# First normalisation and first gates of the feed-forward part placed in the last two attention slots

## The diff under test

The pair 0 of a layer is normalised inside the slot with ages 1 and 2 (`closing`) and the last slot (`ending`), and the three column blocks of its first sequence are computed in the last slot. Step 0 begins with the second sequence. The hidden layer uses the banks 4 to 7 instead of 2 to 5, the normalisation 2 and 3 instead of 1 and 7, the output 0 and 1 instead of 0 and 6; in the last slot the mixed values are transposed into banks 0 and 1 and the output projection writes bank 2. The shifted copy of pair 0 is made one slot earlier than the last slot with a new tile, that of pair 1 in the last slot. The wait of the next layer's first slot for the last state (`ffn_done`) goes to its second slot.

```diff
 # TensorE, slot
+                closing, ending = list(ages) == CLOSING, list(ages) == LAST
+                oT_at, y_at = (0, 2) if ending else (4, 4)
...
-                        pe.wait_ge(ffn_done, lay * B + B)
                     project(0, 0, 6, t, q_mm)
+                if closing:
+                    pe.wait_ge(v_made, at(T, 1, 2, 2))
+                    pe.wait_ge(rq_made, at(T, 1, 2, 2))
+                    for a in range(2):
+                        mean(lay, 0, a, 6 + a)
+                if ending:
+                    pe.wait_ge(ffw_in, FFW_IN * lay + FFW_IN)
+                    pe.wait_ge(hi1_made, lay + 1)
+                    pe.wait_ge(lo1_made, lay + 1)
+                    hidden(lay, 0, 0, 0)
                 if mix:
                     turn_weights(0)
...
+                if closing:
+                    for a in range(2):
+                        variance(lay, 0, a, 6)
+                if ending:
+                    pe.wait_ge(xn_made, 2 * lay * B + 3)
+                    hidden(lay, 0, 0, 1)
                 if score:
+                    if s == 0 and t == 1:
+                        pe.wait_ge(ffn_done, lay * B + B)
                     turn_k(0)
                 if mix:
                     turn_mixed(0)
+                if closing:
+                    for a in range(2):
+                        spread(lay, 0, a, 6 + a)
+                if mix:
                     turn_mixed(1)
+                if ending:
+                    hidden(lay, 0, 0, 2)
                 if score:
                     turn_k(1)
...
-                if list(ages) == [1, 2]:
-                    pe.wait_ge(v_made, at(T, 1, 2, 2))
-                    pe.wait_ge(rq_made, at(T, 1, 2, 2))
-                    for a in range(2):
-                        mean(lay, 0, a, 6 + a)
-                if list(ages) == [2]:
-                    for a in range(2):
-                        variance(lay, 0, a, 6)
 # TensorE, feed
-                    hidden(old, 0, 0)
-                    hidden(old, 0, 1)
-
-                    pe.wait_ge(fl_made, lay * B + old * 2 + 2)
-                    both(mean, (1, 7))
-                    hidden(old, 0, 2)
-                    hidden(old, 1, 0)
-                    both(variance, (1, 1))
-                    output(old, 0)
...
-                for a in range(2):
-                    spread(lay, 0, a, (1, 7)[a])
+                    if old == 0:
+                        hidden(lay, 0, 1, 0)
+                        pe.wait_ge(attn_done, lay * (B * TPS) + B * TPS + TPS)
+                        both(mean, new, (2, 3))
+                    else:
+                        hidden(lay, old, 0, 0)
+                        hidden(lay, old, 0, 1)
+                        pe.wait_ge(fl_made, lay * B + old * 2 + 2)
+                        both(mean, new, (2, 3))
+                        hidden(lay, old, 0, 2)
+                        hidden(lay, old, 1, 0)
+                    both(variance, new, (2, 2))
+                    output(lay, old, 0)
 # ScalarE, slot
+                if ending:
+                    shift(lay, 1)
...
                     act.wait_ge(y_mm, at(T, 3, 1, 1))
+                    if ending:
+                        gate(lay, 0, 0, 0)
                     for c in range(2):
                         act.wait_ge(ot_mm, at(T, 2, 2, c + 1))
-                        pairs(oT, c, 4 + c, oT_made)
+                        pairs(oT, c, (0 if ending else 4) + c, oT_made)
+                    if ending:
+                        gate(lay, 0, 0, 1)
+                        gate(lay, 0, 0, 2)
...
-                if list(ages) == [1, 2]:
+                if (s, t) == (B - 1, 2):
                     act.wait_ge(attn_done, lay * (B * TPS) + 2 * TPS + TPS)
                     shift(lay, 0)
 # VectorE, slot
+                if closing:
+                    dve.wait_ge(addq_made, at(T, 1, 1, 1))
+                    for a in range(2):
+                        center(lay, 0, a, 6 + a)
+                if ending:
+                    norm(lay, 0, 1, 7)
...
                     for c in range(2):
+                        if closing and c:
+                            deviations(lay, 0, 6)
                         dve.wait_ge(pv_mm, at(T, 2, 2, c + 1))
...
+                if closing:
+                    norm(lay, 0, 0, 6)
+                if ending:
+                    for j in range(2):
+                        hidden(lay, 0, 0, j)
                 if 2 in ages:
...
-                    dve.tensor_tensor(now, PS[:, 4, 0:P].unsqueeze(1), now, ALU.add).then_inc(attn_done, 1)
+                    dve.tensor_tensor(now, PS[:, 2 if ending else 4, 0:P].unsqueeze(1), now, ALU.add).then_inc(attn_done, 1)
+                if ending:
+                    hidden(lay, 0, 0, 2)
 # GpSimd: the squares of pair 0 (norm(0)) in the slot with ages 1 and 2
+                    if list(ages) == CLOSING:
+                        norm(0)
```

More of the change, by code:

```diff
@@ L1011, in attention @@
                 slot(lay, B, t, range(t + 1, 3))
+        CLOSING, LAST = [1, 2], [2]
         def at(T, back, n, i):
@@ L1176, in layer, with norm @@
             def layer(lay):
+                def norm(i):
+                    for a in range(2):
+                        pool.wait_ge(cen_made, lay * B + i * 2 + a + 3)
+                        pool.tensor_tensor(sqf[:, a, :], cen[:, a, :], cen[:, a, :], ALU.mult).then_inc(sqf_made, 1)
                 def slot(lay, s, t, ages):
@@ L1212, in layer @@
                 attention(pool, lay, slot)
-                def norm(i):
-                    for a in range(2):
-                        pool.wait_ge(cen_made, lay * B + i * 2 + a + 3)
-                        pool.tensor_tensor(sqf[:, a, :], cen[:, a, :], cen[:, a, :], ALU.mult).then_inc(sqf_made, 1)
                 def step(old, new):
@@ L1232, in step @@
                         split_rest(pool, lay + 1, 0, 0)
-                norm(0)
                 feed_forward(pool, step)
@@ L1318, in turn_mixed @@
                     pe.wait_ge(on_made, at(T, 2, 2, c + 1))
-                    turn(4 + c, lambda j: on[:, 4 * c + j, :, :].rearrange("p r d -> p (r d)"), ot_mm)
+                    turn(oT_at + c, lambda j: on[:, 4 * c + j, :, :].rearrange("p r d -> p (r d)"), ot_mm)
                 def mix_half(c):
@@ L1384, in slot @@
                     for pair in range(PAIRS):
-                        last = pe.matmul(PS[:, 4, 0:P], w_out[:, pair, :], oT[:, pair, :],
+                        last = pe.matmul(PS[:, y_at, 0:P], w_out[:, pair, :], oT[:, pair, :],
                                          start=(pair == 0), stop=(pair == PAIRS - 1))
@@ L1415, in spread @@
                 last.then_inc(rb_mm, 1)
-            def feed(lay):
[L1418 to L1436, removed]
-                def step(old, new):
[L1439 to L1442, removed]
-                    hidden(old, 0, 0)
-                    hidden(old, 0, 1)
-                    pe.wait_ge(fl_made, lay * B + old * 2 + 2)
-                    both(mean, (1, 7))
-                    hidden(old, 0, 2)
-                    hidden(old, 1, 0)
-                    both(variance, (1, 1))
-                    output(old, 0)
[L1453 to L1463, removed]
-                    spread(lay, 0, a, (1, 7)[a])
@@ new lines, in hidden @@
+            def hidden(lay, i, a, j):
+                U = lay * B + i * 2 + a
+                o, w = FC[j]
+                if j == 0:
+                    pe.wait_ge(fl_made, U + 1)
+                for k, (sem_read, done) in enumerate(((gel_made, g_mm), (h_made, a_mm))):
+                    bank = 4 + (6 * a + 2 * j + k) % 4
+                    pe.wait_ge(sem_read, 3 * U + j + 1)
+                    cols = slice(FF * (1 - k) + o, FF * (1 - k) + o + w)
+                    split_matmul(PS[0:w, bank, :], w1_hi[:, cols], w1_lo[:, cols], fh[:, a, :], fl[:, a, :]).then_inc(done, 1)
@@ new lines, in output, with both @@
+            def output(lay, i, a):
+                U = lay * B + i * 2 + a
+                pe.wait_ge(ffn_done, U + B - 1)
+                pe.wait_ge(h_made, 3 * U + 5)
+                for j, (o, w) in enumerate(FC):
+                    last = pe.matmul(PS[:, a, :], w2[0:w, j, :], hT[0:w, a, j, :], start=(j == 0), stop=(j == 2))
+                last.then_inc(y2_mm, 1)
+            def feed(lay):
+                def both(stage, new, banks):
+                    if new is not None:
+                        for a in range(2):
+                            stage(lay, new, a, banks[a])
+                def step(old, new):
+                    if old == 0:
[11 more added lines that the diff above has]
+                    output(lay, old, 0)
+                    hidden(lay, old, 1, 1)
+                    hidden(lay, old, 1, 2)
+                    both(spread, new, (2, 3))
+                    output(lay, old, 1)
@@ L1520, in square @@
                     act.activation(sq[:, i, 512 * c:512 * (c + 1)], PS[:, bank, :], ACT.Square).then_inc(done, 1)
```

(54 more changed lines are left out.)

## The computation

```python
def ffn_layer(x, g, bln, W1, b1, W2, b2):
    mu = x.mean(-1, keepdims=True)
    var = ((x - mu) ** 2).mean(-1, keepdims=True)
    xn = (x - mu) / jnp.sqrt(var + 1e-05) * g + bln
    hg = xn @ W1 + b1
    a, gate = jnp.split(hg, 2, -1)
    return a * jax.nn.gelu(gate, approximate=False) @ W2 + b2
for i in range(DEPTH):
    x = attn_layer(shift_tokens(x), Wqkv[i], q_scale[i], k_scale[i], Wo[i]) + x
    x = ffn_layer(shift_tokens(x), ln_g[i], ln_b[i], W1[i], b1[i], W2[i], b2[i]) + x
```

## The kernel as it stood

| What | Before |
| --- | --- |
| Median of 3 runs | 4059.28 us (4052.47 to 4059.62) |
| Profiled execution, its own time | 4060.79 us |
| Its span in the profile | 4059.0 us |
| TensorE matmul (PE) busy | 3744.3 us, 92% |
| VectorE (DVE) busy | 3281.2 us, 81% |
| GpSimd (POOL) busy | 2608.5 us, 64% |
| ScalarE (ACT) busy | 2183.8 us, 54% |
| Chain that ended last | PE 76%, DVE 6%, issue 3%, ACT 1% |
| Mean granted TensorE clock | 0.974 |

### One profiled run, no edit

The page is one execution under the profiler, slowest core; times in us unless marked ns, Lnnn a source line. Parts: engine busy times, 40 slices in busy tenths (PEclk is TensorE's granted clock), DMA queues, the critical chain, the costliest instruction groups (busy, mean ns, idle before and its releaser), DMA issues.

```text
span 4059.0 us, 166400 instructions
## 1 busy us (share of the span) xinstructions
PE 3744.3 (92%) x67712; PEld 2893.5 (71%) x67712; DVE 3281.2 (81%) x6968; ACT 2183.8 (54%) x3891; POOL 2608.5 (64%) x3038
## 2 busy tenths in 40 slices
PE   3999978999889999889999899998899998899998
PEld 2565657778668877667877677886688886687776
DVE  4666659999679999689987699996799996899876
ACT  1555545666446666446655356664466664466652
POOL 3545437888447877357876188884388873578761
PEclk9999989999999999899999999998999999999999
DMA  2000002222212222112222022222022221122220
GB/s 47 9 6 11 9 26 63 59 59 59 56 27 59 59 59 60 32 47 59 59 59 65 10 63 59 59 60 55 24 59 60 60 59 36 47 59 58 59 51 21
DMA packets 156831, 191.28 MB, mean 47 GB/s; under 512 B 56583, under 2 KB 78085, under 8 KB 156037
## 3 DMA queue, kind: packets, MB, share of 16 engines
q1 hardware_dynamic: 156036, 180.27, 17.6%
HBM read 22.61 MB, written 2.10 MB: 6 GB/s over the span
## 4 chain that ended last, share of the span: by engine, by line
PE 76%; DVE 6%; issue 3%; ACT 1%; POOL 0%; DVEq 0%; ACTq 0%; POOLq 0%
PE PS L1260 18%; PE PS L1246 9%; PE PS L1385 9%; PE PS L1284 8%; PE PS L1248 8%; PE PS L1247 8%; PE PS L1270 7%; PE PS L1435 3%; PE PS L1379 2%; PE PS L1413 1%; PE PS L1406 1%; PE PS L1401 1%; DVE ss L1669 1%; DVE t L1662 1%; DVE m L1674 1%
## 5 line engine op out<-in xcount | busy, mean ns | idle before, releaser
L1183 POOL TENSOR_TENSOR t<-t 128x1024 f32<-128x1024 f32 x384 | 908.1, 2372 | 289.8 <-DVE t L1664 289.4
L1484 ACT ACTIVATE va<-PS 128x512 f32<-128x512 f32 x384 | 230.2, 599 | 961.8 <-PE PS L1248 961.5
L1188 POOL TENSOR_TENSOR t<-t,rn 128x1024 f32<-128x1024 f32 x384 | 723.7, 1906 | 31.0 <-POOL rn L145 31.0
L1246 PE MATMUL PS<-w_hi,xh 128*128 128x512 f32 x1152 | 514.9, 447 | 34.8 <-DVE t L1664 16.0
L1662 DVE TENSOR_TENSOR t<-PS,rope 128x512 f32<-128x512 f32 x768 | 521.8, 679 | 20.3 <-ACT sq L1520 19.4
L1260 PE MATMUL PS<-constants,t 128*128 128x128 f32 x3072 | 449.1, 280 | 23.0 <-POOL t L1188 22.4
L1520 ACT ACTIVATE sq<-PS 128x512 f32<-128x512 f32 x768 | 455.9, 594 | 26.8 <-PE PS L1248 6.5
L1248 PE MATMUL PS<-w_lo,xh 128*128 128x512 f32 x1152 | 461.3, 400 | 0.4 <-issue 0.4
L1247 PE MATMUL PS<-w_hi,xl 128*128 128x512 f32 x1152 | 460.1, 399 | 0.0
L1669 DVE TENSOR_REDUCE ss<-sq 128x16 f32<-128x1024 f32 x384 | 448.0, 1207 | 0.0
L1260 PEld LDWEIGHTS PS<-constants,t 128*128 128x128 f32 x3072 | 356.6, 143 | 72.6 <-POOL t L1188 25.6
(11 more groups left out here) (171 smaller groups left out, 8135.3 us busy)
## 6 DMA issues: line engine op xcount, KB each, us to landing
vs<-va SPq DMA_DIRECT2D x768, 130.0 KB
vs<-va SPq DMA_DIRECT2D x768, 65.0 KB
t<-in_L_ffn_Wqkv SPq DMA_DIRECT2D x18, 512.0 KB, 5.6
w_out<-in_L_ffn_Wo SPq DMA_DIRECT2D x6, 512.0 KB, 4.1
a_normed<-in_L_attn_x SPq DMA_DIRECT2D x8, 256.0 KB, 4.7
a_xa<-a_normed SPq DMA_DIRECT2D x8, 256.0 KB, 3.2
a_xo<-in_L_attn_x SPq DMA_DIRECT2D x8, 256.0 KB, 3.0
out<-total SPq DMA_DIRECT2D x8, 256.0 KB, 3.5
```

Of the source, the lines that this page charges most:

```text
L1183: pool.tensor_tensor(mine[:, i, :], mine[:, i, :], t2[:, i, :], ALU.add).then_inc(done, 1)
L1188: pool.tensor_tensor(h, h, bc(rn[:, H * i:H * (i + 1)], 2, HB), ALU.mult).then_inc(done, 1)
L1246: pe.matmul(out, hi, w_hi, start=True, stop=False)
```

## Expected

TensorE, 92% busy and in order, was taken to bound the kernel. Per layer 15.4 - 6.3 - 1.8 - 1.1 = 6.2 us plus about 1 for the clock, 7.2 times six layers, 43 us: 4016 us, 8 in 10 between 3990 and 4042.

## Timing with the edit

The kernel now needs 1.5% less time.

The changed kernel took 4002.2 us (median of 4 runs, 3991.3 to 4007.05) beside 4059.45 us for the kernel before (4052.47 to 4073.14). The ratio is 0.9851, with a 95% interval of 0.9818 to 0.9884: some 60 us, or 10 us a layer.

A forecast was written before the change was run, and what follows sets the result against it.

The forecast's parts named there:

- 6.2 for the order: Per layer on TensorE's path: 15.4 us go off, 6.3, 1.8 and 1.1 us come on, so 6.2 us saved.
- 1 for the clock: Per layer: about 1 us saved because TensorE's clock falls less often.
- the bridge of 9.2 us: Between output projection and first gate: variance, rsqrt wait, spread and wait for normalised input, 9.2 us a layer, leave TensorE's path.
- the 4.2 us of gates behind it: After the bridge: three pairs of gates, six passes or 1.4 us each, leave that place for the last two attention slots.
- gives 1.1 us back: First feed-forward step: variance comes straight behind the means, so centring and GpSimd square are no longer hidden, about 1.1 us more.
- grows by 6.3 us: First of the two slots: variance 1.8, rsqrt wait some 1.7 with two transposes in between, spread 2.3 to 3.4, about 6.3 us.
- pays 1.8 us for two pairs of gates: Last attention slot: two gate pairs add 2.8 us less about 1 us of waits filled; the first pair fits the softmax wait.
- the 1.98 us of means: The two means move into the first slot's wait, taking 1.98 us a layer off TensorE's path.
- The strongest way to the other side: Variance, rsqrt, spread stay on TensorE's path in the first slot, first step stalls 2 us: 12 us more, 4071 us; slower 0.07.

## Review

### Why the prediction was right in direction and low in size

By the ratio the kernel became some 60 us faster (medians 4059.45 and 4002.2 us; some 53 us in a second series), 10 us a layer by the profiles, where 43 us, 7.2 a layer, were forecast (6.2 for the order, 1 for the clock). The gain lies between the last projection of a layer and its last gate: six such stretches went from 690.5 to 630.5 us. The main cause is the order. With TensorE's waits in both orders filled by spare products, which nobody reads, and its granted clock at 1.00 of full speed, a stretch takes 109.5 us in the old order and 102.4 us in the new one, 7.1 us a layer. The clock is the rest, 2.9 us: against those 109.5 us the old order's stretch took 115.1 us in the mean (5.6 lost to the clock), against those 102.4 us the new order's took 105.1 us (2.7 lost).

- The forecast said that the bridge of 9.2 us between the attention's output projection and the first gate, and the 4.2 us of gates behind it, leave the path, and that the first step of the feed-forward part (step 0) gives 1.1 us back: -12.3 us. From the end of the output projection to the last gate a layer went from 79.8 to 66.9 us, -12.9 us. The path is right and the size near, but 1.8 us of it are the clock: at 1.00 in both orders, with the spare products, the part went from 77.1 to 66.0 us, -11.1 us. The bridge of 9.2 us held spread at 3.42 us, which takes 2.05 us at a clock of 1.00. The new wait between means and variance measured 1.11 us.
- It said that the first of the last two attention slots grows by 6.3 us through variance, a rsqrt wait of 1.7 us and spread. From the last projection to the end of its scores the slot went from 20.4 to 26.8 us, +6.4 us. The sum is right, in part by luck: spread took 3.47 to 3.79 us where 2.3 to 3.4 us was forecast, and the wait was 1.6 us in two layers and 0.73 to 0.96 us in four. At a clock of 1.00 in both orders the slot grows by 5.5 us (19.4 to 24.9).
- It said that the second of these slots, a layer's last, pays 1.8 us for two pairs of gates, less than the 1.98 us of means that leave it: -0.2 us. From the scores to the end of the output projection it went from 14.9 to 11.5 us, -3.4 us. This is the term that was mis-sized. At a clock of 1.00 in both orders the slot takes 13.0 and 11.5 us, so 1.5 us of this are the order and 1.9 us the clock.
- The order's part has two reasons. VectorE centred the first pair before it took up the row maxima; now it takes them up as soon as the scores are there (they ended at 1079.41 us before the change and at 1080.14 us after it), and the time from the scores to the transposes of the weights fell from 5.5 to 2.9 us. Of these 2.6 us only the means' 1.98 had been counted. And the two pairs of gates cost 1.0 us instead of 1.8: with the gates put back in step 0 the slot took 10.4 us in the two layers in which its clock stayed at 1.00, with them in it 11.4 us. Two rows of VectorE before the change, and the second of them after it:

```profile
1081.48 0.69 DVE L1627 TENSOR_TENSOR t<-fsf,PS 128x512 f32<-128x512 f32 x1 [0.17 <-PE PS L1401]
1082.09 1.22 DVE L1674 TENSOR_REDUCE m<-PS 128x16 f32<-128x1024 f32 x1
...
1080.18 1.22 DVE L1709 TENSOR_REDUCE m<-PS 128x16 f32<-128x1024 f32 x1 [0.50 <-PE PS L1273]
```

- For the clock 1 us a layer was forecast, and it gave 2.9: 1.9 in the second slot and 1.8 behind it, less some 0.8 lost in the first slot, where spread now runs at 0.50 to 0.55. The rows from which the forecast was made are those of the first layer, whose stretch was the shortest of the six (112.3 us at a clock of 0.95; the fourth took 119.6 us at 0.89). The view by stretches shows it in the second slot itself, here of the first, second and fourth layers before the change (stretch, its length, busy time and instructions of PE, PEld, DVE, ACT and POOL, granted clock, DMA share, GB/s):

```profile
1079.40:1093.00 13.60, 9.05 (x168) 6.74 (x167) 5.54 (x10) 5.67 (x10) 2.03 (x2) 0.87 0.27 84
1650.30:1667.60 17.30, 11.73 (x166) 8.74 (x166) 5.60 (x9) 7.29 (x11) 2.04 (x2) 0.68 0.20 67
...
2801.10:2819.00 17.90, 11.23 (x166) 8.56 (x167) 5.61 (x10) 7.30 (x11) 2.04 (x2) 0.75 0.21 63
```

and after it:

```profile
1080.10:1091.60 11.50, 10.11 (x182) 8.25 (x180) 7.88 (x13) 7.57 (x11) 0.00 (x0) 1.00 0.24 83
1647.00:1658.40 11.40, 10.01 (x180) 8.18 (x180) 7.88 (x13) 7.57 (x11) 0.00 (x0) 1.00 0.26 79
...
2780.10:2791.60 11.50, 10.10 (x182) 8.24 (x180) 7.89 (x14) 7.57 (x11) 0.00 (x0) 1.00 0.27 82
```

The slot holds more products than before (some 180 records against 167) and is shorter, in part because the clock stays at 1.00 where it had been at 0.68 to 0.87. The Trainium skill, "TensorE: Matmul & The Clock Gate", section "HAM oscillation — how this bites in real kernels", advises for a loop of products that waits for its transfers to restructure the loop so that TensorE's clock stays up. Here TensorE waits for other engines and not for transfers, and the trace agrees: over the whole stretch the clock was 0.89 to 0.95 in the old order and is 0.95 to 0.98 in the new one.

The strongest way to the other side, that the chain of variance, rsqrt and spread stays whole on the path in the first slot and 12 us are lost, did not come. The slot did grow by 6.4 us, but the time after it shrank by 16.3 us (3.4 in the second slot, 12.9 behind it).

What the gates and the banks bring was tested apart. With the normalisation alone moved, and the gates back in step 0, the ratio was 0.9872 (0.9846 to 0.9897) beside 0.987 for the whole change in a later series and 0.9851 in the first: the gates' share is 6.5 to 10.4 us of 56.1 to 60.0 us by the stretch and not resolved by the times. With the other banks and the moved wait alone the ratio was 0.9997 (0.9983 to 1.0011): nothing.

Left open is why the second slot's clock differed between layers of one execution, and why the attention slots, which no kernel here changes in a layer's middle, took 2723.7 us for six layers in one profile and 2743.1 us in another; the runs of a kernel differ by about as much.

### What to carry to other kernels

Where a serial chain stands alone between two busy parts, try first to spread it over the waits of the part ahead of it: here that alone brought 49.6 us of 56.1 to 60.0 us by the stretch. Then see whether filling the rest with products still pays. Before sizing such a move, compare the same stretch in all repetitions of the loop with its granted clock, since one repetition can be the cheapest: here the first layer's stretch was 1.2 to 7.3 us shorter than the others. To tell what a wait costs by itself from what it costs through the clock, fill it with products that nobody reads, in the old order and in the new one.

### What the runs showed of the hardware

Products that nobody reads made the kernel faster: seven a layer, of 0.99 us each, in the waits of the old order gave 0.9918 (0.9891 to 0.9945), with the clock at 1.00 in five of six stretches where it had been 0.89 to 0.95.

The 16 products of a layer's first spread took 2.05 us at a granted clock of 1.00, after a wait of 0.72 us, and between 3.42 and 3.79 us at 0.50 to 0.58 in the six layers before and the six after the change. The Trainium skill, "TensorE: Matmul & The Clock Gate", section "Part 1: The HAM clock gate", names two levels, 1.2 and 2.4 GHz; the trace agrees nearly, with granted clocks of 0.50 and 1.00 and times of 3.78 and 2.05 us, a ratio of 1.84.

No long wait stood before the low clock: in the changed kernel spread ran at 0.50 to 0.55 although no wait of TensorE in the 15 us before it was longer than 1.62 us. There were two of note in each layer, one of 0.94 to 1.07 us for the softmax and one of 0.73 to 1.62 us for the rsqrt.

Waits of like length did not always have the same effect: with a softmax wait of 3.52 us in each of the six layers the second slot's granted clock before the change was 0.87 in four layers and 0.68 and 0.75 in two, and with spare products in the waits 1.00 in five layers and 0.86 in one.
